# Two buffers for the routed down weights and for the shared experts' gate and up weights

## The chip, the cores and the metric

One Trainium2 chip, of which the program uses one core. The core has five engines that run side by side: TensorE (PE in the rows; PEld are its weight loads), VectorE (DVE), ScalarE (ACT), GpSimd (POOL) and SyncE (SP), which here issues nearly all transfers. Each engine takes its instructions in the order in which they stand, and waits at semaphores for the others. The metric is the device time of one execution in microseconds (us).

## The reference, cut to what matters

A layer norm feeds two branches, whose product is added to the input: `x + s * silu(f)`. The branch `s` is a selective state space model over 2 x 2048 tokens of width 512 with 64 states a channel; `f` is a mixture of experts, in which each token goes to two of 16 routed experts and to both shared experts.

```python
def step(h, inp):                       # one token, all 512 channels and 64 states
    dt, b, xt, c = inp
    h = jnp.exp(dt[..., None] * A) * h + dt[..., None] * b[:, None, :] * xt[..., None]
    return h, jnp.einsum('bdn,bn->bd', h, c)

y = gelu(x @ g + gb) * (x @ w1 + b1)    # one expert: gate and up ...
out = y @ w2 + b2                       # ... and down
f = x + shared(x) + sum_over_top2(weight * routed(x))
```

All is in float32.

## The kernel before

The 4096 tokens are cut into 8 chunks of 512. **Phase one** (to about 228 us) normalizes, projects and routes all chunks. It uses the projection weights `xpw_sb`, and per chunk the tiles `drT` (the input of the step size's projection) and `bcT` (B and C of the state space model). **Phase two** (to about 3260 us) runs the recurrence, chunk by chunk, in 64 steps each, one for each state: ScalarE makes `dA = exp(...)` for four groups of 128 channels, VectorE scans each group along the 512 tokens (`h`, line 1097), TensorE transposes the result to tokens x channels (`hT`), and ScalarE (`ch`, line 862) and VectorE (`yacc`, line 1107) multiply it by C and add it up. GpSimd multiplies the scan's other input `dbx`. At the **end** the rows of the experts are gathered and the branches are joined.

The experts run in the gaps of phase two on TensorE. Tokens are sorted by expert into 80 blocks of 128; a block belongs to one expert, and up to 10 blocks are worked in a chunk. A block's pieces of work ("turns") are `tok` (transpose its tokens), `rgate` (gate and up product, weights `wgu`), `hid` (transpose the hidden layer) and `rdown` (down product, weights `wd`, line 1286). The shared experts have, for each chunk, `gate` and `up` (weights `sw`, line 1297, two halves of the hidden layer for each of two experts) and `sdown`. The down products of a block stand one chunk behind its `rgate`; the last chunk works its own as well, 20 in all.

The order is written out by hand in three tables: `FIRST` for the first chunk, `USUAL` for chunks 1 to 6 and `FINAL` for the last. A step has three slots for turns on TensorE; a row of the table gives the slots that are left empty ahead of a turn, the pieces in a slot, and the turn. In `USUAL`, `rdown` of block 4 stands one step behind that of block 3, `rdown` of block 6 one step behind that of block 5, and `up` of shared expert 1 begins in the slot behind `up` of shared expert 0:

```python
(0, 1, "rdown", 3), (0, 1, "hid", 4), (0, 1, "rdown", 4), ...
(0, 1, "up", 0, 1), (0, 1, "up", 1, 0), (1, 4, "up", 1, 1), (1, 1, "rdown", 5), (0, 1, "hid", 6), (1, 1, "rdown", 6),
```

All turns share one PSUM bank `ffn` (the rows call it `FP`). When a turn has filled it (`bank_filled`), ScalarE or VectorE copies it out at its own place in that engine's order (`bank_freed`), and only then may the next turn begin. The result of `rdown` is copied by ScalarE into the one buffer `yo` (line 814), which SyncE stores to `y_scratch` (line 535); ScalarE's next copy waits for that store to have landed (`yo_out`).

SyncE's order follows from the same tables. In every step it loads a row of B for a later step (`bbc`, line 496), waiting for GpSimd's `dbx`, and then does the tasks of that step. One step behind an `rdown` it waits for the product to be done and loads the next block's down weights into `wd` (line 488, 512 KB); one step later it stores `yo`. One step behind the second half of a `gate` or an `up` it loads the next of the four shared weights into `sw` (line 492, 512 KB). TensorE waits for `wd_in` or `sw_in` before the first piece of a turn.

Of the kernel before, what the change touches and what calls it, by code (L numbers as in the profile page):

```python
# [25 lines left out]
ACT = mybir.ActivationFunctionType  # L26
AX = mybir.AxisListType.X

P = 128
DIM = 512  # L30
# [168 lines left out]
def build(nc, x, xpw, dtw, wa, ow, cols, a_log, ew, eb, ebr, eb2, eye, tri, iota, mask, tokid, out):  # L199
# [17 lines left out]
    with ExitStack() as ctx:  # L217
        def sb(name, shape, dt=F32):
            return ctx.enter_context(nc.sbuf_tensor(name, shape, dt))
# [30 lines left out]
        wgu = sb("wgu", [P, 2, G, F])  # L250
        wd = sb("wd", [P, FT, DIM])
        sw = sb("sw", [P, G, F])
        brow = sb("brow", [1, 2 * F])
# [8 lines left out]
        rstd = sb("rstd", [P, TS])  # L262
        drT = sb("drT", [P, T])
        bcT = sb("bcT", [2 * NS, T])
        cc = sb("cc", [P, TILES, NS])
# [131 lines left out]
        f_out, s_out = sem("f_out"), sem("s_out")  # L397
        gate_in, up_in, wd_in, sw_in = sem("gate_in"), sem("up_in"), sem("wd_in"), sem("sw_in")
        xg_in = sem("xg_in")
# [30 lines left out]
        def _(sp):  # L430
# [56 lines left out]
            def load_wd(v):  # L487
                sp.dma_start(wd[:], ew[bass.ds(expert(v), 1), :, 2 * G * F:].rearrange("o p (k d) -> (o p) k d", k=FT))\
                    .then_inc(wd_in, 16)

            def load_shared(e, half):
                sp.dma_start(sw[:], ew[E + e, :, half * G * F:(half + 1) * G * F].rearrange("p (k f) -> p k f", k=G))\
                    .then_inc(sw_in, 16)

# [19 lines left out]
            load_gate_up(0)  # L514
            load_wd(0)
            load_shared(0, 0)

            def task(c, what):
# [6 lines left out]
                elif kind == "wd":  # L525
                    turn = what[1:]
                    if (c, turn) in ORD and block_of(turn, c) + 1 < BLOCKS:
                        sp.wait_ge(bank_filled, ORD[c, turn] + 1)
                        load_wd(block_of(turn, c) + 1)
                elif kind == "yo":  # L530
                    turn = what[1:]
                    if (c, turn) in ORD:
                        v = block_of(turn, c)
                        sp.wait_ge(bank_freed, ORD[c, turn] + 1)
                        sp.dma_start(y_dram[v * P:(v + 1) * P, :], yo[:]).then_inc(yo_out, 16)
                elif kind in ("gate", "up"):
                    e = what[1]
                    if (c, kind, e) != (CHUNKS - 1, "up", SH - 1):
                        sp.wait_ge(bank_filled, ORD[c, what] + 1)
                        load_shared((e + 1) % SH, (kind == "up") ^ (e == SH - 1))  # L540
                elif kind == "f" and c:
                    sp.wait_ge(bank_freed, ORD[c - 1, ("sdown", TS - 1)] + 1)
                    sp.dma_start(f_v[c], xn0[:]).then_inc(f_out, 16)
                elif kind == "xT":
                    sp.wait_ge(bank_filled, ORD[c, ("y",) if c else ("list",)] + 1)
                    sp.dma_start(x0T[:], xt_dram[c]).then_inc(xT_in, 16)
                elif kind == "xn":
                    if c:
                        sp.wait_ge(f_out, c * 16)
                    else:  # L550
                        sp.wait_ge(bank_filled, ORD[c, ("list",)] + 1)
                    sp.dma_start(xn0[:], xn_v[c]).then_inc(n_in, 16)
                elif kind == "s" and c:
                    sp.wait_ge(bank_freed, ORD[c, ("s", TS - 1)] + 1)
                    sp.dma_start(s_v[c], s_sb[:]).then_inc(s_out, 16)
# [74 lines left out]
            sp.wait_ge(up_in, BLOCKS * 32)  # L630
            sp.wait_ge(wd_in, BLOCKS * 16)
            sp.wait_ge(sw_in, CHUNKS * 2 * SH * 16)

# [94 lines left out]
        def _(act):  # L728
# [22 lines left out]
            def projected(c, p):  # L751
# [3 lines left out]
                act.wait_ge(p1_pe, c * 4 + 2)  # L755
                act.activation(drT[:], hT[0][:], ACT.Copy).then_inc(p1_act, 1)
                act.wait_ge(p1_pe, c * 4 + 3)
                act.wait_ge(bt_out, c * 16 + HEAD)
                act.activation(bcT[:], hT[1][:], ACT.Copy).then_inc(p1_act, 1)

# [409 lines left out]
        def _(pe):  # L1170
# [20 lines left out]
            def projections(c, p):  # L1191
# [14 lines left out]
                for g in range(G):  # L1206
                    pe.matmul(pre_bank[g][:], dtw_sb[:, g * P:(g + 1) * P], drT[:], start=True, stop=True)\
                        .then_inc(pre_done, 1)
# [33 lines left out]
            def part(c, turn, k):  # L1242
# [40 lines left out]
                elif kind == "rdown":  # L1283
                    if k == 0:
                        pe.wait_ge(wd_in, block_of(turn, c) * 16 + 16)
                    op = pe.matmul(ffn[:], hidrT[:, k, :], wd[:, k, :], start=(k == 0), stop=last)  # L1286
                elif kind == "s":
# [4 lines left out]
                elif kind in ("gate", "up"):  # L1292
                    e, f = at
                    if k == 0 and f == 0:
                        pe.wait_ge(xT_in, c * 16 + 16)
                        pe.wait_ge(sw_in, (c * 2 * SH + (kind == "up") * SH + e + 1) * 16)
                    op = pe.matmul(ffn[:], sw[:, k, f * P:(f + 1) * P], x0T[:, k, :], start=(k == 0), stop=last)  # L1297
                else:
# [128 lines left out]
```

## Time and profile before

| | |
|---|---|
| median of 3 runs | 3394.86 us (3393.84 to 3396.75) |
| the profiled execution | 3395.43 us |
| its span, first to last instruction | 3393.6 us |
| VectorE, TensorE, ScalarE, GpSimd busy | 3078.6, 2988.5, 2736.9, 2646.1 us |
| phase two | about 236 to 3260 us |
| loads of `wd`; of `sw` | 80; 32 |

All durations below are from the profiled execution, and its own time stands over the span by 1.8 us. An engine's idle time is put down to what ended it. What an idle time is worth depends on whether an engine that has no time to spare stood because of it, so the idle times of several engines are read beside each other.

### The profile page before, as it was taken

Reading aid. Unit: us, or ns where it says so; the run is one execution under the profiler, and the core shown is the slowest. Engines: PE = TensorE matmul, PEld = TensorE weight load, DVE = VectorE, ACT = ScalarE, POOL = GpSimd, SP = SyncE. Lnnn points to the kernel's source line nnn. Section 1 sums busy time; section 2 is a strip of 40 time slices with the busy share of each in tenths; the row PEclk is TensorE's granted clock in tenths of the full one; section 3 lists DMA queues with packets and bytes.
Section 4 is the critical chain, followed back from the end, with each engine's and each line's share of the span. In section 5 each row is a group of like instructions: output and inputs, shape, how many; then the busy total and the mean of one; then the engine's idle time right before and its main releaser. Section 6 shows DMA issues by size and latency. Waiting matters only on the chain.

```text
span 3393.6 us, 54600 instructions
## 1 busy us (share of the span) xinstructions
PE 2988.5 (88%) x18212; PEld 2177.1 (64%) x18212; DVE 3078.6 (91%) x3083; ACT 2736.9 (81%) x4795; POOL 2646.1 (78%) x1286
## 2 busy tenths in 40 slices
PE   7948899998999899998999899998999899889850
PEld 4637666676677667776677666776777666666640
DVE  6889999998999899998999899998999899879866
ACT  5858888888889878988888878987898888778751
POOL 1138878897889778987888788987888788778765
PEclk8969999999999999999999999999999999999985
DMA  5653322533353334433353334443353234434379
GB/s 195 241 189 107 106 85 94 168 102 102 112 168 128 106 100 146 149 116 99 120 182 102 103 105 145 148 125 100 122 168 115 93 105 155 134 116 139 94 248 356
DMA packets 188838, 465.47 MB, mean 137 GB/s; under 512 B 19757, under 2 KB 20269, under 8 KB 184339
## 3 DMA queue, kind: packets, MB, share of 16 engines
q1 hardware_dynamic: 177043, 424.29, 38.4%
q0 software_dynamic: 11520, 37.76, 3.4%
q8 instruction: 143, 2.34, 0.3%
q14 instruction: 132, 1.08, 0.1%
HBM read 383.32 MB, written 78.65 MB: 136 GB/s over the span
## 4 chain that ended last, share of the span: by engine, by line
PE 57%; DVE 17%; issue 9%; ACT 7%; DMA 6%; POOL 4%; SPq 1%; DVEq 0%; POOLq 0%; ACTq 0%
PE hT L1322 13%; DVE h L1097 11%; PE hT L1328 9%; PE FP L1277 7%; PE FP L1297 5%; PE hT L1344 5%; PE FP L1328 4%; ACT ch L862 3%; PE FP L1286 3%; PE FP L1304 3%; DMA wd<-in_ew 2%; PE FP L1291 2%; PE FP L1275 2%; POOL dbx L662 2%; ACT dA L856 1%
## 5 line engine op out<-in xcount | busy, mean ns | idle before, releaser
L662 POOL TENSOR_TENSOR dbx<-spl,bbc 128x1024 f32<-128x1024 f32 x1024 | 2405.9, 2369 | 471.4 <-DVE h L1097 448.0
L1097 DVE TENSOR_TENSOR_SCAN h<-dA,state,dbx 128x512 f32<-128x512 f32 x2048 | 2472.6, 1263 | 93.8 <-ACT dA L856 87.7
L856 ACT ACTIVATE dA<-sp,A 128x512 f32<-128x512 f32 x2048 | 1405.9, 688 | 228.8 <-DVE h L1097 222.4
L862 ACT ACTIVATE ch<-hT,cc 128x512 f32<-128x512 f32 x1536 | 1042.9, 679 | 201.7 <-PE hT L1322 90.3
L1322 PE MATMUL hT<-eye_sb,h 128*128 128x128 f32 x6144 | 944.5, 277 | 39.2 <-ACT ch L862 31.0
L1322 PEld LDWEIGHTS hT<-eye_sb,h 128*128 128x128 f32 x6144 | 730.9, 142 | 260.6 <-ACT ch L862 201.1
L1328 PEld LDWEIGHTS hT<-eye_sb,ch 128*128 128x128 f32 x4096 | 475.1, 142 | 363.6 <-ACT ch L862 179.5
L1328 PE MATMUL hT<-eye_sb,ch 128*128 128x128 f32 x4096 | 576.2, 279 | 95.4 <-ACT ch L862 94.5
L1107 DVE SCALAR_TENSOR_TENSOR yacc<-hT,cc,yacc 128x512 f32<-128x512 f32 x504 | 372.2, 739 | 100.3 <-PE hT L1322 98.9
L1344 PE MATMUL hT<-eye_sb,h 128*128 128x128 f32 x2048 | 347.3, 280 | 51.2 <-DVE h L1097 46.7
L1277 PE MATMUL FP<-wgu,xgT 128*128 128x512 f32 x640 | 319.5, 602 | 0.0
L1328 PE MATMUL FP<-eye_sb,ch 128*128 128x128 f32 x2048 | 312.5, 276 | 0.0
L1344 PEld LDWEIGHTS hT<-eye_sb,h 128*128 128x128 f32 x2048 | 249.2, 142 | 90.7 <-DVE h L1097 50.1
L1297 PE MATMUL FP<-x0T,sw 128*128 128x512 f32 x512 | 253.0, 602 | 19.1 <-DMA sw<-in_ew 14.9
L1328 PEld LDWEIGHTS FP<-eye_sb,ch 128*128 128x128 f32 x2048 | 244.4, 143 | 0.0
L1286 PE MATMUL FP<-wd,hidrT 128*128 128x512 f32 x320 | 163.6, 620 | 33.1 <-DMA wd<-in_ew 31.4
L1277 PEld LDWEIGHTS FP<-wgu,xgT 128*128 128x128 f32 x640 | 103.0, 191 | 68.3 <-issue 68.3
L1304 PE MATMUL FP<-swd,hid 128*128 128x512 f32 x256 | 127.2, 599 | 0.0
L1297 PEld LDWEIGHTS FP<-x0T,sw 128*128 128x128 f32 x512 | 85.0, 194 | 62.3 <-issue 56.7
L1291 PE MATMUL FP<-ow_sb,zT 128*128 128x512 f32 x224 | 112.1, 606 | 5.2 <-ACT xgT L809 5.2
L641 POOL TENSOR_SCALAR veps<-mv 128x4 f32<-128x4 f32 x16 | 3.6, 224 | 144.8 <-DVE mv L941 144.8
L884 ACT ACTIVATE state<-h 128x4 f32<-128x4 f32 x512 | 102.5, 200 | 0.0
(205 smaller groups left out, 1874.4 us busy)
## 6 DMA issues: line engine op xcount, KB each, us to landing
bbc<-bt_scratch SPq DMA_DIRECT2D x512, 256.0 KB, 3.9
wgu<-in_ew SPq DMA_DIRECT2D x160, 512.0 KB, 3.8
wd<-in_ew SPq DMA_DIRECT2D x80, 512.0 KB, 3.9
y_scratch<-yo SPq DMA_DIRECT2D x80, 256.0 KB, 4.5
sw<-in_ew SPq DMA_DIRECT2D x32, 512.0 KB, 3.6
h<-in_x SPq DMA_DIRECT2D x8, 1024.0 KB, 9.3
spl<-u_scratch SPq DMA_DIRECT2D x32, 256.0 KB, 3.7
sp<-d_scratch SPq DMA_DIRECT2D x32, 256.0 KB, 3.6
```

What stands on the lines that cost most here:

```text
L662: pool.tensor_tensor(dbx[:, k % 2, at, :], spl[:, at, :], bbc[:, k, :].unsqueeze(1).to_broadcast([P, 2, T]), ALU.mult).then_inc(dbx_done, 1)
L856: act.activation(dA[g % 2][:], sp[:, g, :], ACT.Exp, scale=A[:, g, n % NS:n % NS + 1])\
L862: act.activation(ch[:, s - 1, :], hT[0 if s == 3 else s - 1][:], ACT.Copy, scale=cc[:, c * TS + s, q:q + 1]).then_inc(ch_done, 1)
L1097: dve.tensor_tensor_scan(h[:, n % 2, g, :], dA[g % 2][:], dbx[:, n % 2, g, :], state[:, g, begin:begin + 1], ALU.mult, ALU.add).then_inc(s ...
L1107: dve.scalar_tensor_tensor(y, hT[1][:], weight, y, ALU.mult, ALU.add).then_inc(y_done, 1)
L1277: op = pe.matmul(ffn[:].rearrange("p (a f) -> p a f", a=2), xgT[:, k - 1, :], wgu[:, :, k - 1, :], start=False, stop=last)
L1286: op = pe.matmul(ffn[:], hidrT[:, k, :], wd[:, k, :], start=(k == 0), stop=last)
L1297: op = pe.matmul(ffn[:], sw[:, k, f * P:(f + 1) * P], x0T[:, k, :], start=(k == 0), stop=last)
L1304: op = pe.matmul(ffn[:], hid[:, e, f, rows], swd[e][:, f, :], start=False, stop=last)
L1322: last = pe.transpose(to[:, g * P:(g + 1) * P], hb[:, g, s * P:(s + 1) * P], eye_sb[:])
L1328: last = pe.matmul(acc[s][:, g * P:(g + 1) * P], ch[:, s - 1, g * P:(g + 1) * P], eye_sb[:], start=(at % NS == 0 and g == 0), stop=(at % N ...
L1344: last = pe.transpose(hT[0][:, g * P:(g + 1) * P], hb[:, g, 3 * P:4 * P], eye_sb[:])
```

## The change

`wd` and `sw` become pairs. The second `wd` is the memory of `xpw_sb`, the second `sw` that of `drT` and `bcT`, which are put together into one tile `drbc`; phase one alone uses these. Block v uses `wd[v % 2]`, and behind the `rdown` of block v the weights of block v + 2 are loaded instead of v + 1. Shared expert e uses `sw[e]`: behind its `gate` its `up` is loaded, behind its `up` its `gate` of the next chunk. Each buffer has a semaphore of its own. At the start of phase two both buffers of each pair are filled. TensorE's, VectorE's, ScalarE's and GpSimd's instructions stand in the same order as before.

```diff
--- before.py
+++ after.py
@@ -248,8 +248,9 @@
         nhalf = sb("nhalf", [P, TS])
 
         wgu = sb("wgu", [P, 2, G, F])
-        wd = sb("wd", [P, FT, DIM])
-        sw = sb("sw", [P, G, F])
+        wd = sb("wd", [P, FT, DIM]), xpw_sb[:].rearrange("p g r -> p (g r)").rearrange("p (k d) -> p k d", k=FT)
+        drbc = sb("drbc", [P, 2, T])
+        sw = sb("sw", [P, G, F]), drbc[:].rearrange("p a t -> p (a t)").rearrange("p (k f) -> p k f", k=G)
         brow = sb("brow", [1, 2 * F])
 
         xn0 = sb("xn0", [P, TS, DIM])
@@ -260,8 +261,7 @@
         mv = sb("mv", [P, TS, 2])
         veps = sb("veps", [P, TS])
         rstd = sb("rstd", [P, TS])
-        drT = sb("drT", [P, T])
-        bcT = sb("bcT", [2 * NS, T])
+        drT, bcT = drbc[:, 0, :], drbc[:, 1, :]
         cc = sb("cc", [P, TILES, NS])
         sp = sb("sp", [P, G, T])
         spl = sb("spl", [P, G, T])
@@ -395,7 +395,7 @@
         dmat_done = sem("dmat_done")
         xT_in = sem("xT_in")
         f_out, s_out = sem("f_out"), sem("s_out")
-        gate_in, up_in, wd_in, sw_in = sem("gate_in"), sem("up_in"), sem("wd_in"), sem("sw_in")
+        gate_in, up_in, wd_in, sw_in = sem("gate_in"), sem("up_in"), [sem(f"wd_in{i}") for i in range(2)], [sem(f"sw_in{i}") for i in range(SH)]
         xg_in = sem("xg_in")
         yo_out = sem("yo_out")
         bank_filled = sem("bank_filled")
@@ -485,12 +485,12 @@
                 sp.dma_start(brow[:], ebr[bass.ds(i, 1), :]).then_inc(up_in, 16)
 
             def load_wd(v):
-                sp.dma_start(wd[:], ew[bass.ds(expert(v), 1), :, 2 * G * F:].rearrange("o p (k d) -> (o p) k d", k=FT))\
-                    .then_inc(wd_in, 16)
+                sp.dma_start(wd[v % 2][:], ew[bass.ds(expert(v), 1), :, 2 * G * F:].rearrange("o p (k d) -> (o p) k d", k=FT))\
+                    .then_inc(wd_in[v % 2], 16)
 
             def load_shared(e, half):
-                sp.dma_start(sw[:], ew[E + e, :, half * G * F:(half + 1) * G * F].rearrange("p (k f) -> p k f", k=G))\
-                    .then_inc(sw_in, 16)
+                sp.dma_start(sw[e][:], ew[E + e, :, half * G * F:(half + 1) * G * F].rearrange("p (k f) -> p k f", k=G))\
+                    .then_inc(sw_in[e], 16)
 
             def load_b(row, j):
                 sp.dma_start(bbc[:, j, :], bt_dram[row, :].partition_broadcast(P)).then_inc(b_in[j], 16)
@@ -512,8 +512,10 @@
                 load_b(j, j)
             sp.wait_ge(be_done, 1)
             load_gate_up(0)
-            load_wd(0)
-            load_shared(0, 0)
+            for i in range(2):
+                load_wd(i)
+            for i in range(SH):
+                load_shared(i, 0)
 
             def task(c, what):
                 kind = what[0]
@@ -524,9 +526,9 @@
                         load_gate_up(v)
                 elif kind == "wd":
                     turn = what[1:]
-                    if (c, turn) in ORD and block_of(turn, c) + 1 < BLOCKS:
+                    if (c, turn) in ORD and block_of(turn, c) + 2 < BLOCKS:
                         sp.wait_ge(bank_filled, ORD[c, turn] + 1)
-                        load_wd(block_of(turn, c) + 1)
+                        load_wd(block_of(turn, c) + 2)
                 elif kind == "yo":
                     turn = what[1:]
                     if (c, turn) in ORD:
@@ -535,9 +537,9 @@
                         sp.dma_start(y_dram[v * P:(v + 1) * P, :], yo[:]).then_inc(yo_out, 16)
                 elif kind in ("gate", "up"):
                     e = what[1]
-                    if (c, kind, e) != (CHUNKS - 1, "up", SH - 1):
+                    if (c, kind) != (CHUNKS - 1, "up"):
                         sp.wait_ge(bank_filled, ORD[c, what] + 1)
-                        load_shared((e + 1) % SH, (kind == "up") ^ (e == SH - 1))
+                        load_shared(e, kind == "gate")
                 elif kind == "f" and c:
                     sp.wait_ge(bank_freed, ORD[c - 1, ("sdown", TS - 1)] + 1)
                     sp.dma_start(f_v[c], xn0[:]).then_inc(f_out, 16)
@@ -628,8 +630,9 @@
             sp.wait_ge(xg_in, BLOCKS * 16)
             sp.wait_ge(gate_in, BLOCKS * 16)
             sp.wait_ge(up_in, BLOCKS * 32)
-            sp.wait_ge(wd_in, BLOCKS * 16)
-            sp.wait_ge(sw_in, CHUNKS * 2 * SH * 16)
+            for i in range(2):
+                sp.wait_ge(wd_in[i], BLOCKS // 2 * 16)
+                sp.wait_ge(sw_in[i], CHUNKS * 2 * 16)
 
 
         @block.gpsimd
@@ -753,10 +756,10 @@
                 act.activation(aff[:, bass.ds(c * TS, TS), :], hT[3][:, 0:TS * E].rearrange("p (s e) -> p s e", s=TS),
                                ACT.Exp, scale=-1.0).then_inc(p1_act, 1)
                 act.wait_ge(p1_pe, c * 4 + 2)
-                act.activation(drT[:], hT[0][:], ACT.Copy).then_inc(p1_act, 1)
+                act.activation(drT, hT[0][:], ACT.Copy).then_inc(p1_act, 1)
                 act.wait_ge(p1_pe, c * 4 + 3)
                 act.wait_ge(bt_out, c * 16 + HEAD)
-                act.activation(bcT[:], hT[1][:], ACT.Copy).then_inc(p1_act, 1)
+                act.activation(bcT, hT[1][:], ACT.Copy).then_inc(p1_act, 1)
 
                 act.wait_ge(du_out[p], (c - p) * 16 + HEAD)
                 for g in range(G):
@@ -1204,7 +1207,7 @@
                     last.then_inc(p1_pe, 1)
                 pe.wait_ge(p1_act, c * 3 + 5)
                 for g in range(G):
-                    pe.matmul(pre_bank[g][:], dtw_sb[:, g * P:(g + 1) * P], drT[:], start=True, stop=True)\
+                    pe.matmul(pre_bank[g][:], dtw_sb[:, g * P:(g + 1) * P], drT, start=True, stop=True)\
                         .then_inc(pre_done, 1)
                 pe.wait_ge(p1_act, c * 3 + 6)
                 for s in range(TS):
@@ -1282,8 +1285,8 @@
                         op = pe.transpose(ffn[:, f * P:(f + 1) * P], hidr[:, f * P:(f + 1) * P], eye_sb[:])
                 elif kind == "rdown":
                     if k == 0:
-                        pe.wait_ge(wd_in, block_of(turn, c) * 16 + 16)
-                    op = pe.matmul(ffn[:], hidrT[:, k, :], wd[:, k, :], start=(k == 0), stop=last)
+                        pe.wait_ge(wd_in[block_of(turn, c) % 2], block_of(turn, c) // 2 * 16 + 16)
+                    op = pe.matmul(ffn[:], hidrT[:, k, :], wd[block_of(turn, c) % 2][:, k, :], start=(k == 0), stop=last)
                 elif kind == "s":
                     if k == 0:
                         pe.wait_ge(ycopy_done, c * NA)
@@ -1293,8 +1296,8 @@
                     e, f = at
                     if k == 0 and f == 0:
                         pe.wait_ge(xT_in, c * 16 + 16)
-                        pe.wait_ge(sw_in, (c * 2 * SH + (kind == "up") * SH + e + 1) * 16)
-                    op = pe.matmul(ffn[:], sw[:, k, f * P:(f + 1) * P], x0T[:, k, :], start=(k == 0), stop=last)
+                        pe.wait_ge(sw_in[e], (c * 2 + (kind == "up") + 1) * 16)
+                    op = pe.matmul(ffn[:], sw[e][:, k, f * P:(f + 1) * P], x0T[:, k, :], start=(k == 0), stop=last)
                 else:
                     rows = slice(at[0] * P, (at[0] + 1) * P)
                     if k == 0:
```

SyncE at the start of phase two, before (`be_u` holds the expert of each block; the last row is the next steps' loads of B):

```order
L485 DMA brow<-in_ebr 1x512
L478 TENSOR_LOAD be_u
L478 ISA x2
L488 ISA
L488 DMA wd<-in_ew 128x1024
L492 DMA sw<-in_ew 128x1024
L496 DMA bbc<-bt_scratch 128x512 x7
```

and with the change, where `xpw_sb` is the second `wd` and `drbc` the second `sw`:

```order
L485 DMA brow<-in_ebr 1x512
L478 TENSOR_LOAD be_u
L478 ISA x2
L488 ISA
L488 DMA wd<-in_ew 128x1024
L478 TENSOR_LOAD be_u
L478 ISA x2
L488 ISA
L488 DMA xpw_sb<-in_ew 128x1024
L492 DMA sw<-in_ew 128x1024
L492 DMA drbc<-in_ew 128x1024
L496 DMA bbc<-bt_scratch 128x512 x7
```

One expert number and two loads more stand ahead of the first load of B that waits for GpSimd.

SyncE in chunk 1 behind the `rdown` of blocks 3 and 4, before:

```order
L488 DMA wd<-in_ew 128x1024
L496 DMA bbc<-bt_scratch 128x512
L535 DMA y_scratch<-yo 128x512
L478 TENSOR_LOAD be_u
L478 ISA x2
L488 ISA
L488 DMA wd<-in_ew 128x1024
L496 DMA bbc<-bt_scratch 128x512
L535 DMA y_scratch<-yo 128x512
L496 DMA bbc<-bt_scratch 128x512
L492 DMA sw<-in_ew 128x1024
```

and with the change:

```order
L488 DMA xpw_sb<-in_ew 128x1024
L496 DMA bbc<-bt_scratch 128x512
L537 DMA y_scratch<-yo 128x512
L478 TENSOR_LOAD be_u
L478 ISA x2
L488 ISA
L488 DMA wd<-in_ew 128x1024
L496 DMA bbc<-bt_scratch 128x512
L537 DMA y_scratch<-yo 128x512
L496 DMA bbc<-bt_scratch 128x512
L492 DMA drbc<-in_ew 128x1024
```

The rows stand at the same places. The first load now brings the weights of block 5 and no longer those of block 4, the second those of block 6, and the last the `up` half of expert 1 and no longer that of expert 0.

## Rows read from the trace of the kernel before

**Rows 1.** The page, parts 1 and 4: busy shares; the chain that ended last.

```profile
PE 2988.5 (88%) x18212; PEld 2177.1 (64%) x18212; DVE 3078.6 (91%) x3083; ACT 2736.9 (81%) x4795; POOL 2646.1 (78%) x1286
...
PE 57%; DVE 17%; issue 9%; ACT 7%; DMA 6%; POOL 4%; SPq 1%; DVEq 0%; POOLq 0%; ACTq 0%
```

**Rows 2.** Busy time by engine, seven chunks of phase two together.

```profile
sum 2653.00, PE 2472.87 PEld 1807.47 DVE 2468.94 ACT 2255.21 POOL 2216.95; mean PE 353.27 PEld 258.21 DVE 352.71 ACT 322.17 POOL 316.71
```

**Rows 3.** Waits of the span: who, for whom, us, times, longest us.

```profile
DVE yacc L1107 <- PE hT L1322: 98.9, 172, 6.4
...
PE FP L1286 <- DMA wd<-in_ew: 31.4, 18, 3.6
...
PE FP L1297 <- DMA sw<-in_ew: 14.9, 8, 2.3
```

**Rows 4.** Idle time of TensorE until `wd` and `sw`, 607:2845: us, times.

```profile
  DMA wd<-in_ew: 19.3, 12
...
  DMA sw<-in_ew: 12.2, 6
```

**Rows 5.** Timeline, `rdown` of block 4, chunk 2: start, us, engine, line, [idle <-releaser].

```profile
1148.01 0.35 SPq L488 DMA_DIRECT2D wd<-in_ew  x1
...
1148.88 0.43 SPq L535 DMA_DIRECT2D y_scratch<-yo  x1
...
1152.57 1.96 PE L1286 MATMUL FP<-wd,hidrT 128*128 128x512 f32 x4 [1.85 <-DMA wd<-in_ew]
...
1154.56 0.60 ACT L814 ACTIVATE yo<-FP 128x512 f32<-128x512 f32 x1 [1.83 <-PE FP L1286]
...
1155.87 0.69 ACT L862 ACTIVATE ch<-hT,cc 128x512 f32<-128x512 f32 x1
...
1156.31 0.75 DVE L1107 SCALAR_TENSOR_TENSOR yacc<-hT,cc,yacc 128x512 f32<-128x512 f32 x1 [1.97 <-PE hT L1322]
...
1156.97 0.60 PE L1322 MATMUL hT<-eye_sb,h 128*128 128x128 f32 x4
```

**Rows 6.** Tile `yo` from 1148.5 to 1149.5: the landing of that one store.

```profile
DMA to landing us min/median/max: 4.9/4.9/4.9
```

**Rows 7.** Timeline, `rdown` of block 4, chunks 4 and 6, TensorE and VectorE.

```profile
1897.30 2.69 PE L1286 MATMUL FP<-wd,hidrT 128*128 128x512 f32 x3 [2.06 <-DMA wd<-in_ew]
...
1902.74 0.75 DVE L1107 SCALAR_TENSOR_TENSOR yacc<-hT,cc,yacc 128x512 f32<-128x512 f32 x1 [3.87 <-PE hT L1322]
...
2640.37 1.96 PE L1286 MATMUL FP<-wd,hidrT 128*128 128x512 f32 x4 [1.44 <-DMA wd<-in_ew]
...
2644.11 0.75 DVE L1107 SCALAR_TENSOR_TENSOR yacc<-hT,cc,yacc 128x512 f32<-128x512 f32 x1 [1.55 <-PE hT L1322]
```

**Rows 8.** Behind three of 26 waits: stretch, us, busy by engine, clock, DMA share, GB/s.

```profile
835.60:841.60 6.00, 6.00 (x22) 4.02 (x23) 2.97 (x4) 3.15 (x5) 3.12 (x2) 0.72 0.12 44
...
1152.60:1158.60 6.00, 6.00 (x35) 4.34 (x36) 4.04 (x5) 3.67 (x8) 3.24 (x3) 1.00 0.36 100
...
3196.10:3202.10 6.00, 6.00 (x20) 4.48 (x21) 0.51 (x1) 1.36 (x3) 1.45 (x1) 0.56 0.05 17
```

**Rows 9.** Timeline, `up` of shared expert 1, chunk 1, TensorE and VectorE.

```profile
835.59 1.67 PE L1297 MATMUL FP<-x0T,sw 128*128 128x512 f32 x2 [2.26 <-DMA sw<-in_ew]
...
839.46 1.28 DVE L1097 TENSOR_TENSOR_SCAN h<-dA,state,dbx 128x512 f32<-128x512 f32 x1 [2.60 <-ACT dA L856]
```

**Rows 10.** Timeline, `rdown` of block 6, chunks 1, 3 and 6.

```profile
864.41 0.75 DVE L1107 SCALAR_TENSOR_TENSOR yacc<-hT,cc,yacc 128x512 f32<-128x512 f32 x1 [2.75 <-PE hT L1322]
...
1605.69 1.10 PE L1286 MATMUL FP<-wd,hidrT 128*128 128x512 f32 x2 [1.01 <-DMA wd<-in_ew]
...
1608.58 0.75 DVE L1107 SCALAR_TENSOR_TENSOR yacc<-hT,cc,yacc 128x512 f32<-128x512 f32 x1 [0.28 <-PE hT L1322]
...
2727.95 0.75 DVE L1107 SCALAR_TENSOR_TENSOR yacc<-hT,cc,yacc 128x512 f32<-128x512 f32 x1 [3.81 <-PE hT L1322]
```

**Rows 11.** Timeline of SyncE at the start of phase two.

```profile
238.17 29.75 SPq L496 DMA_DIRECT2D bbc<-bt_scratch  x7
```

## The prediction

> **What bounds the kernel now.** The page first. VectorE is busy 91% of the span, TensorE 88%, and the chain that ended last runs through TensorE for 57% and through transfers for 6% [rows 1]. Neither engine alone is the limit: in the seven chunks from 607 to 3260 us VectorE works 2469 of 2653 us [rows 2], so it idles 26 us a chunk although it has work in every step. The list of waits says on whom: its running sum `yacc` waited 98.9 us for TensorE [rows 3]. So TensorE's own waits come next. The change can touch two of them, `wd` with 31.4 us in 18 waits and `sw` with 14.9 us in 8 [rows 3]. Together 46.3 us, 1.4% of the span. The windowed views of the two tiles place them: 12 of the `wd` waits (19.3 us) and 6 of the `sw` waits (12.2 us) lie in chunks 1 to 6, two and one a chunk [rows 4]. By subtraction the six other `wd` waits, all in the last chunk, hold 12.1 us, and the two other `sw` waits 2.7: 2.3 in the last chunk, 0.4 in the first.
>
> The three places of a usual chunk can be read from the table `USUAL`. Place A is the down product of block 4, one step behind that of block 3; place S is `up` of shared expert 1, directly behind `up` of expert 0; place B is block 6 behind block 5. Each has one buffer, and its load is issued only when the product before has read it. In the timeline of A in chunk 2 the load leaves at 1148.01 and TensorE stands 1.85 us until 1152.57; 3.7 us on, VectorE stands 1.97 us for TensorE [rows 5].
>
> **Part by part.** *The waits.* With two buffers the load that A, S or B needs is issued one use earlier, a step of over 5 us or far more, and a load lands within 4 to 5 us of its issue (at A it left at 1148.01 and ended the wait at 1152.57 [rows 5]). All 26 waits go.
>
> *What a wait costs VectorE.* At A the two idle times move together: TensorE 1.85 and VectorE 1.97 in chunk 2 [rows 5], 1.44 and 1.55 in chunk 6 [rows 7]. VectorE's is 0.1 longer both times, so there is no slack between them and each us of wait is a us of the chain. The exception, 2.06 and 3.87 in chunk 4 [rows 7], shows a second cost: after that wait TensorE ran at the lower clock. In stretches of 6 us behind the 26 waits the granted clock is 1.00 behind 15 (A in chunk 2 is one) and lower behind 11, first at 835.60 with 0.72, last at 3196.10 with 0.56 [rows 8]. That is 1.2 GHz for part of the stretch. The work lost is (1 - 0.72) x 6 = 1.7 us for each of ten and (1 - 0.56) x 6 = 2.6 us for the last: 19 us that go with the waits.
>
> *Place A, six chunks:* 8.8 us of waits and one lower clock, 1.7: 10.5 us.
>
> *Place S, six chunks:* 12.2 us of waits and five lower clocks, 8.4: 20.6 us. In chunk 1 TensorE waits 2.26, runs slow, and VectorE stands 2.60 at its next scan, with smaller gaps after it [rows 9].
>
> *Place B, six chunks:* 10.5 us of waits and two lower clocks would be 13.9. But here there is cover: in chunk 3 TensorE waits 1.01 and VectorE only 0.28 [rows 10]. So 0.73 of each is hidden, and VectorE's own idle is the gain: six waits, 2.75 in the first chunk, 3.81 in the last [rows 10], 9.3 together. If TensorE can use the lead that it then has, at most those 0.7 each, 4.2 more; I take none, since its next transposes need the scans.
>
> *Last chunk:* 12.1 + 2.3 of waits, and three lower clocks, 1.7 + 1.7 + 2.6: 20.4 us. *First chunk:* 0.4.
>
> *What is late next: the store of `yo`.* The product's result leaves through one buffer `yo`, and ScalarE may refill it only when the store before has landed. At A in chunk 2 the store is issued at 1148.88 [rows 5] and lands 4.9 us later [rows 6], at 1153.78; ScalarE's copy stood at 1154.56 [rows 5]. So 0.78 us are free, and the copy, which would now be wanted 1.85 earlier, is held for 1.07. Behind it on ScalarE are the next exponential and the weighted copy `ch` at 1155.87 [rows 5], for which TensorE's transposes at 1156.97 wait [rows 5]. Copy, exponential and `ch` without a pause take some 0.5 + 0.65 + 0.69 = 1.84 by the starts in that timeline, so `ch` ends at 1153.78 + 1.84, about 1155.6, where TensorE would be at 1156.97 - 1.85, about 1155.1. So 0.5 of the 1.85 stays lost: a hold costs what it has beyond some 0.55 us. With the same margin of 0.8 the waits of chunks 1, 3 and 5 cost nothing, chunk 6 loses 0.1 and chunk 4, with wait and clock 3.7, an estimated 0.9 because its store has that much longer to land: 1.5 us over the six. In the last chunk three waits come with a lower clock, so that the copy is wanted 3.5 us and more earlier; I take 1 us for each, 3 us, as in chunk 4. At B and S I take nothing: S has no store, and B's product has the 0.7 of cover.
>
> *Costs.* At the start of phase two SyncE issues two more loads and reads one more expert number, under 2 us; its next instruction there waits until 238.17 anyway [rows 11], and `wd` and `sw` are first read far later. Everywhere else it issues the same number of loads behind the same waits, so no queue is moved. `drT` and `bcT` only change address: 0.
>
> *Sum.* 0.4 + (10.5 - 1.5) + 20.6 + 9.3 + (20.4 - 3) = 56.7 us. The profiled execution took 3395.4 us (the median of the runs is 3394.9, so no correction): 3395.4 - 56.7 = 3338.7, say **3339 us**, 1.7% less. Bounds: without any hold and with the lead at B used, 61.2 + 4.2 = 65, or 3330. If the clock gave nothing back, 56.7 - 19.4 = 37, or 3358.
>
> **The rivals.** *1. The store of `yo` takes over.* If every hold costs in full, a `wd` wait gives only the margin of 0.8 at A and in the last chunk, 12 x 0.8 = 9.6; S, B and the two odd `sw` waits stay (20.6 + 9.3 + 2.7): 42, or 3353 us. For it: the margin is that small. Against it: the slack of 0.55 worked out above.
>
> *2. The clock falls anyway.* The lower stretches have another cause and move elsewhere: 3358 us. For it: only 11 of 26 waits are followed by one. Against it: they stand right behind the longer waits, and the engine idled before each.
>
> *3. VectorE is the limit and nothing comes back:* 3395 us. For it: 91% busy. Against it: the pairs of idle times in [rows 5, 7] have the same size. The Trainium skill (Perfetto Trace Analysis, Identifying the Most-Contended Engine) would have the engine with the highest occupancy optimized first, which here is VectorE, and not TensorE's waits; by that rule the time stays near 3395. The trace disagrees so far as VectorE's gaps behind these waits are TensorE's.
>
> *4. Slower, by the same store.* Both loads and stores share SyncE's queue, and a store is issued just behind a `wd` load. If its landing became x us longer than the 4.9 of [rows 6], ScalarE would stand at the 18 close pairs for x less the margin of 0.8: a cost of 18 (x - 0.8), against the 23.3 that S and the odd `sw` waits give in any case. Above x = 2.1 the gain is gone, from x = 2.5 the kernel is slower by over 0.2%, and at x = 3 it takes 3395 + 40 - 23 = 3412 us. Against it: no transfer becomes larger, and none but S's moves.
>
> That the change does not do what it says is hardly open: order and semaphores show the load for two blocks on at each old place.
>
> **How the numbers follow.** Forecast 0.82 (3330 to 3348), rival 1 0.08 (3353), rival 2 0.05 (3358), rival 3 0.02, rival 4 0.03. The range, 3330 to 3354, holds the first two and leaves out rival 2's end. 0.2% is 6.8 us, about what a measurement of this kernel can tell from no change. Faster 0.95, within 0.02, slower 0.03.
>
> **What would show it.** In the profile after: no wait of `FP` for `wd` or `sw`; VectorE's `yacc` waits for TensorE down from 98.9 by some 35 to 45 us, those for ScalarE's `dA` by some 10 to 15; granted clock 1.00 at A, S and B; usual chunks of about 366 us instead of 371 to 375, the last about 398 instead of 415; a new wait of ScalarE's `yo` for its store of about 1 us at A. Waits of TensorE for `ch` grown by as much as `wd` and `sw` lost would make the forecast wrong, as would ScalarE standing at `yo` for 2 us and more.

## The result, and the profile after

| | before | after |
|---|---|---|
| median | 3395.81 us (3393.84 to 3397.79, 4 runs) | 3338.43 us (3335.67 to 3340.58, 4 runs) |
| span of the profiled execution | 3393.6 us | 3334.9 us |

The ratio is 0.9831 with a 95% interval of 0.9814 to 0.9848: 57.4 us less, against 56.7 forecast. The forecast time was 3339. A line of TensorE, VectorE or ScalarE has a number 3 higher in after than in before, and SyncE's store of `yo` one 2 higher; in the experiments the shift is up to 7.

The page of the changed kernel, busy shares and the chain that ended last, as in [rows 1]:

```profile
PE 2970.3 (89%) x18212; PEld 2164.4 (65%) x18212; DVE 3076.1 (92%) x3083; ACT 2734.8 (82%) x4795; POOL 2645.1 (79%) x1286
...
PE 55%; DVE 19%; issue 10%; ACT 8%; DMA 4%; POOL 4%; SPq 1%; DVEq 0%; POOLq 0%; ACTq 0%
```

Every engine does the same instructions for about the same time; only the idle time between them is shorter. TensorE's busy time fell by 18 us with no instruction fewer; with that goes the mean granted clock, which rose from 0.956 to 0.962, so that less of the work ran at the lower clock. The chain's share of transfers fell from 6% to 4%. The seven chunks from 610 to 3202 us together, as in [rows 2]:

```profile
sum 2592.00, PE 2452.05 PEld 1791.25 DVE 2466.01 ACT 2252.54 POOL 2216.69; mean PE 350.29 PEld 255.89 DVE 352.29 ACT 321.79 POOL 316.67
```

VectorE works 2466 us as before, in 2592 instead of 2653: it idles 18 us a chunk instead of 26. The list of waits of the changed kernel says which idle time went (who, for whom, us, times, longest), as in [rows 3]:

```profile
PE hT L1331 <- ACT ch L865: 96.3, 130, 3.5
...
DVE h L1100 <- ACT dA L859: 73.7, 43, 6.5
...
DVE yacc L1110 <- PE hT L1325: 55.8, 148, 5.9
...
ACT yo L817 <- DMA y_scratch<-yo: 11.3, 11, 2.6
```

and two lines of the kernel before that [rows 3] leaves out:

```profile
PE hT L1328 <- ACT ch L862: 94.5, 121, 3.5
...
DVE h L1097 <- ACT dA L856: 87.7, 50, 6.5
```

`yacc` waits 55.8 us for TensorE instead of 98.9. There is no wait of `FP` for a `wd` or `sw` transfer any more. TensorE's wait for `ch` is 96.3 against 94.5, so what it lost at the weights did not come back there. ScalarE's wait for the store of `yo` is new.

To see where the 58.7 us of the span went, take each step from the start of its first scan to that of the next, in both traces, and subtract. The sums by place, in us, with two experiments that are told below beside them (steps at which two executions differ without a cause in the change are in them too):

| | forecast | changed kernel | `wd` doubled alone | `sw` doubled alone |
|---|---|---|---|---|
| first chunk | 0.4 | 0.1 | -0.2 | -0.1 |
| place A, chunks 1 to 6 | 9.0 | 9.2 | 8.8 | 0.3 |
| place S, chunks 1 to 6 | 20.6 | 22.0 | 3.6 | 22.0 |
| place B, chunks 1 to 6 | 9.3 | 11.2 | 11.2 | 1.0 |
| other steps of chunks 1 to 6 | 0 | 0.7 | 1.9 | 0.9 |
| last chunk | 17.4 | 16.9 | 13.8 | 3.0 |
| **phase two** | **56.7** | **59.9** | **39.1** | **27.0** |

Phase two began 3.0 us later than in the execution of before (238.8 against 235.9) and what follows it took 1.8 less, which makes 58.7. Usual chunks last 365.3 to 366.3 us and the last 398.1, as the forecast's 366 and 398.

Place S in chunk 1 of the changed kernel, TensorE and VectorE, where [rows 9] showed 2.26 and 2.60 of idle time (start, us, engine, line, form):

```profile
837.39 1.88 PE L1300 MATMUL FP<-x0T,drbc 128*128 128x512 f32 x4
...
842.59 3.62 DVE L1100 TENSOR_TENSOR_SCAN h<-dA,state,dbx 128x512 f32<-128x512 f32 x3
```

and two stretches of 6 us, behind S and at the chunk's `gelu` step (us, busy by engine, granted clock, DMA share, GB/s), to be read beside [rows 8]:

```profile
837.00:843.00 6.00, 6.00 (x40) 4.47 (x38) 5.99 (x7) 4.91 (x9) 4.69 (x2) 1.00 0.14 53
...
809.32:815.32 6.00, 5.35 (x28) 4.44 (x28) 5.61 (x6) 4.63 (x9) 2.77 (x2) 0.72 0.11 39
```

Neither engine idles at S, and the clock is 1.00 there, where before it was 0.72. The one stretch at the lower clock that each usual chunk keeps is at `gelu`; the change doesn't touch it.

Place A in chunk 2 of the changed kernel, to be read beside [rows 5]:

```profile
1143.15 0.36 SPq L488 DMA_DIRECT2D xpw_sb<-in_ew  x1
...
1144.32 0.42 SPq L537 DMA_DIRECT2D y_scratch<-yo  x1
...
1145.36 1.88 PE L1289 MATMUL FP<-wd,hidrT 128*128 128x512 f32 x4
...
1148.42 0.60 ACT L817 ACTIVATE yo<-FP 128x512 f32<-128x512 f32 x1 [0.88 <-DMA y_scratch<-yo]
...
1149.71 5.18 DVE L1100 TENSOR_TENSOR_SCAN h<-dA,state,dbx 128x512 f32<-128x512 f32 x4
...
1155.29 0.75 DVE L1110 SCALAR_TENSOR_TENSOR yacc<-hT,cc,yacc 128x512 f32<-128x512 f32 x1 [0.40 <-PE hT L1325]
```

The load goes into the other buffer, the product begins without a wait, and ScalarE's copy is then held 0.88 us until the store has landed. The four scans behind it take 5.18 us instead of the 4.80 of four scans that nothing holds (the last experiment but one shows them), and `yacc` waits 0.40.

### The profile page after: what moved, and what is told of

Read it like the earlier page. It is cut to its first block, busy times and chain, and to the rows that moved or that the text cites. A ratio compares the mean times of both kernels' runs of the same rounds, so it can differ in the third digit from the quotient of the medians.

```text
span 3334.9 us, 54601 instructions
## 1 busy us (share of the span) xinstructions
PE 2970.3 (89%) x18212; PEld 2164.4 (65%) x18212; DVE 3076.1 (92%) x3083; ACT 2734.8 (82%) x4795; POOL 2645.1 (79%) x1286
## 4 chain that ended last, share of the span: by engine, by line
PE 55%; DVE 19%; issue 10%; ACT 8%; DMA 4%; POOL 4%; SPq 1%; DVEq 0%; POOLq 0%; ACTq 0%
DVE h L1100 13%; PE hT L1325 13%; PE hT L1331 9%; PE FP L1280 7%; PE FP L1300 5%; PE hT L1347 5%; PE FP L1331 4%; ACT ch L865 4%; PE FP L1307 3%; PE FP L1294 2%; PE FP L1278 2%; POOL dbx L665 2%; PE FP L1289 2%; DVE yacc L1110 2%; ACT dA L859 1%
## 5 line engine op out<-in xcount | busy, mean ns | idle before, releaser
L1100 DVE TENSOR_TENSOR_SCAN h<-dA,state,dbx 128x512 f32<-128x512 f32 x2048 | 2472.9, 1263 | 80.0 <-ACT dA L859 73.7
L1331 PE MATMUL hT<-eye_sb,ch 128*128 128x128 f32 x4096 | 574.9, 278 | 97.1 <-ACT ch L865 96.3
L1110 DVE SCALAR_TENSOR_TENSOR yacc<-hT,cc,yacc 128x512 f32<-128x512 f32 x504 | 371.7, 738 | 57.0 <-PE hT L1325 55.8
L1347 PE MATMUL hT<-eye_sb,h 128*128 128x128 f32 x2048 | 348.2, 280 | 51.5 <-DVE h L1100 46.7
L1300 PE MATMUL FP<-x0T,sw 128*128 128x512 f32 x256 | 126.2, 596 | 4.1 <-ACT xgT L812 4.1
L1300 PE MATMUL FP<-x0T,drbc 128*128 128x512 f32 x256 | 123.5, 595 | 0.3 <-ACT yo L817 0.2
L1278 PE MATMUL FP<-brow,ones_sb 1*128 1x512 f32 x160 | 90.2, 643 | 5.8 <-DMA brow<-in_ebr 5.8
```

The source lines that it names most:

```text
L1100: dve.tensor_tensor_scan(h[:, n % 2, g, :], dA[g % 2][:], dbx[:, n % 2, g, :], state[:, g, begin:begin + 1], ALU.mult, ALU.add).then_inc(s ...
L1110: dve.scalar_tensor_tensor(y, hT[1][:], weight, y, ALU.mult, ALU.add).then_inc(y_done, 1)
L1300: op = pe.matmul(ffn[:], sw[e][:, k, f * P:(f + 1) * P], x0T[:, k, :], start=(k == 0), stop=last)
L1331: last = pe.matmul(acc[s][:, g * P:(g + 1) * P], ch[:, s - 1, g * P:(g + 1) * P], eye_sb[:], start=(at % NS == 0 and g == 0), stop=(at % N ...
L1347: last = pe.transpose(hT[0][:, g * P:(g + 1) * P], hb[:, g, 3 * P:4 * P], eye_sb[:])
```

## The experiments

The first four kernels were compared with runs of the kernel before that have a median of 3390.13 us (15 runs), the other three with runs that have 3389.95 (9 runs).

**The parts alone.** *wd_only* takes `sw` back to one buffer and leaves the rest of the change:

```diff
-        sw = sb("sw", [P, G, F]), drbc[:].rearrange("p a t -> p (a t)").rearrange("p (k f) -> p k f", k=G)
+        sw = sb("sw", [P, G, F])
...
-                    if (c, kind) != (CHUNKS - 1, "up"):
+                    if (c, kind, e) != (CHUNKS - 1, "up", SH - 1):
                         sp.wait_ge(bank_filled, ORD[c, what] + 1)
-                        load_shared(e, kind == "gate")
+                        load_shared((e + 1) % SH, (kind == "up") ^ (e == SH - 1))
```

> Only the routed down weights get their second buffer; the shared weights keep one. Forecast theory (every wait is a piece of the chain, terms add up): places A and B of chunks 1 to 6 and the last chunk's wd waits come back, 9.0 + 9.3 + (12.1 + 6.0 - 3) = 33.4 us, from the trace after rather 9.2 + 11.2 + 14.3 = 34.7; so 3360 to 3363 us, ratio 0.990. The sw waits stay at about 15 us in 8, place S with its lower clocks as before, and the hold of ScalarE's yo at A is there. Rival (VectorE's cover: the waits of one kind are hidden behind those of the other): below 20 us, over 3375.

Measured: 3360.76 us, ratio 0.9903 (0.9887 to 0.9920). Its list of waits:

```profile
DVE yacc L1109 <- PE hT L1324: 62.7, 150, 6.3
...
PE FP L1299 <- DMA sw<-in_ew: 14.9, 8, 2.4
```

*sw_only* takes `wd` back in the same way:

```diff
-        wd = sb("wd", [P, FT, DIM]), xpw_sb[:].rearrange("p g r -> p (g r)").rearrange("p (k d) -> p k d", k=FT)
+        wd = sb("wd", [P, FT, DIM])
...
-                    if (c, turn) in ORD and block_of(turn, c) + 2 < BLOCKS:
+                    if (c, turn) in ORD and block_of(turn, c) + 1 < BLOCKS:
                         sp.wait_ge(bank_filled, ORD[c, turn] + 1)
-                        load_wd(block_of(turn, c) + 2)
+                        load_wd(block_of(turn, c) + 1)
```

> Only the shared experts' weights get their second buffer; the down weights keep one. Forecast theory: 0.4 + 20.6 + 2.3 = 23.3 us, from the trace after 24 to 25 (rows at S 21.9, last chunk 2.6); so 3371 to 3373 us, ratio 0.993. The wd waits stay at about 31 us in 18. Together with the run of the down weights alone the gains add up to that of the whole change, 57 us, within 4. Rival (gains overlap): the two gains together exceed 57 by over 8 us, or stay under it by over 8.

Measured: 3371.84 us, ratio 0.9939 (0.9922 to 0.9955). Its list of waits:

```profile
DVE yacc L1109 <- PE hT L1324: 89.6, 163, 6.3
...
PE FP L1288 <- DMA wd<-in_ew: 31.7, 19, 3.3
```

Both times and both ratios came out as expected; the sum of the gains did not. The kernel before was faster beside these runs, and in medians 29.4 and 18.3 us make 47.7: 9.3 short of 57, where a difference of 4 was allowed, and over 8, as the rival by which gains overlap had it. The ratios can't tell: 0.97% and 0.61%, each known to about 0.17, make 1.58%, and the whole measured 1.69% here and 1.46% in *again* below. The steps can. In each run the untouched tile waits as long as before. A and B give 8.8 and 11.2 us with `wd` alone, 9.2 and 11.2 with both; S gives 22.0 with `sw` alone and with both; the last chunk's 13.8 and 3.0 make its 16.9. So A and B belong to `wd`, S to `sw`, the last chunk to both, and by place the gains do not overlap. The 3.6 us at S without a second `sw` are two of its waits that were not followed by a lower clock in that execution.

**The placement alone.** *layout* is the kernel before with `drT` and `bcT` put together, and nothing else:

```diff
+        drbc = sb("drbc", [P, 2, T])
...
-        drT = sb("drT", [P, T])
-        bcT = sb("bcT", [2 * NS, T])
+        drT, bcT = drbc[:, 0, :], drbc[:, 1, :]
```

> Nothing of the buffering: one buffer of each, but drT and bcT are put together into drbc at the place that they have with the change. Forecast theory: addresses cost nothing, 3395 to 3397 us, ratio 1.000, and phase two begins at 235 to 239 us as the spread of phase one has it. Rival (the 3 us by which phase two began later in the profile after come from the new place of drT and bcT): first scan at about 239 us, 3399 us.

Measured: 3389.23 us, ratio 0.9991 (0.9980 to 1.0002), no change, and phase two began at 237.9 us, as expected. Its waits stand as in [rows 3]:

```profile
DVE yacc L1107 <- PE hT L1322: 97.3, 174, 6.6
...
PE FP L1286 <- DMA wd<-in_ew: 30.1, 19, 3.5
...
PE FP L1297 <- DMA sw<-in_ew: 15.4, 8, 2.4
```

**Wait or clock.** *filled* is the kernel before, with two matmuls (four in the rows) at place S ahead of the wait for `sw`, in chunks 1 to 6:

```diff
+                        if kind == "up" and e == SH - 1 and 0 < c < LAST:
+                            for g in range(2):
+                                pe.matmul(ffn[:], ow_sb[:, g, 0:P], x0T[:, g, :], start=True, stop=True)
                         pe.wait_ge(sw_in, (c * 2 * SH + (kind == "up") * SH + e + 1) * 16)
```

> The kernel before, one buffer of each, with two extra matmuls of 512 columns at place S of chunks 1 to 6, put ahead of the wait for sw; they write the bank that the turn then overwrites, and nothing reads them. The load leaves and lands as before, so TensorE goes on at the same moment, but it stood for some 0.2 to 0.6 us instead of 1.85 to 2.27. Forecast theory (after a wait TensorE runs at the lower clock and that is a cost of its own, five times 1.7 us at S): the granted clock behind S is 1.00 in all six chunks, 8 us come back although no wait of the chain is shorter, 3387 to 3389 us. Rival 2 (the clock falls anyway): the clock behind S stays at about 0.72 in most chunks and the time at 3395 to 3397.

Measured: 3381.48 us, ratio 0.9969 (0.9953 to 0.9985), 8.7 us less than the kernel before in medians. Place S in chunk 1, TensorE and VectorE:

```profile
836.20 1.88 PE L1298 MATMUL FP<-x0T,ow_sb 128*128 128x512 f32 x4
...
838.27 1.12 PE L1300 MATMUL FP<-x0T,sw 128*128 128x512 f32 x2 [0.18 <-DMA sw<-in_ew]
...
841.17 2.63 DVE L1097 TENSOR_TENSOR_SCAN h<-dA,state,dbx 128x512 f32<-128x512 f32 x2 [1.26 <-ACT dA L856]
```

and the 6 us behind that wait:

```profile
838.80:844.80 6.00, 6.00 (x36) 4.24 (x35) 4.26 (x4) 4.18 (x8) 4.63 (x2) 1.00 0.15 37
```

The weights come at about the same time as before, and TensorE can do nothing useful until they are there. But the engine is not idle meanwhile, the clock behind the wait is 1.00 in all six chunks (0.72 before in five of them), and in chunk 1 VectorE stands 1.26 us at its scan instead of 2.60. The steps at S gained 2.01, 1.95, 1.42, 0.06, 1.65 and 1.78 us, 8.9 together. A small part of that is not the clock: counted from the end of the product before, the first product with the new weights began 0.36, 0.30, 0.08, 0.01 and 0.14 us earlier in chunks 1, 2, 4, 5 and 6, and 0.23 later in chunk 3. Without that difference each of five chunks gains 1.64 or 1.65 us, 8.2 together, where the prediction put 8.4 on five lower clocks, and chunk 4, the one that had none before, gains nothing. So the lower clock is a cost of its own that follows from the idle wait, and rival 2, by which it falls anyway, is out. What the second buffer gives on top, 22.0 - 8.2 = 13.8 us, is the wait itself. That execution also gained 6.1 us at B, 4.3 in the last chunk and 1.9 at A, where the kernel is unchanged: not every idle wait is followed by a lower clock, and which are differs between executions. So the verdict rests on the five places of S and on the ratio.

**Is `yo` what is late next?** Three kernels ran side by side. *again* is the changed kernel once more.

> The changed kernel once more, beside the two that build on it: 57 us under the kernel before, ratio 0.983. The start of phase two, 238.8 us in its first profile and 235.9 in that of before, lies anywhere between 235 and 242 us; which stretches run at the lower clock at the gelu steps may differ.

Measured: 3338.41 us, ratio 0.9854 (0.9839 to 0.9869). The time is that of the first comparison (3338.43); the gain in medians is 51.5 us and not 57, since the kernel before was 5.9 us faster here. Its line for ScalarE's wait at the store of `yo`, 11 holds as before:

```profile
ACT yo L817 <- DMA y_scratch<-yo: 9.9, 11, 2.0
```

*yo_two* adds a second buffer for `yo`, in the memory of `dtw_sb` that phase one alone uses, each with a semaphore:

```diff
+        yo2 = yo, dtw_sb
...
-                        sp.dma_start(y_dram[v * P:(v + 1) * P, :], yo[:]).then_inc(yo_out, 16)
+                        sp.dma_start(y_dram[v * P:(v + 1) * P, :], yo2[v % 2][:]).then_inc(yo_out[v % 2], 16)
...
-                    act.wait_ge(yo_out, block_of(turn, c) * 16 + HEAD)
-                    act.activation(yo[:], ffn[:], ACT.Copy).then_inc(bank_freed, 1)
+                    v = block_of(turn, c)
+                    act.wait_ge(yo_out[v % 2], v // 2 * 16 + HEAD)
+                    act.activation(yo2[v % 2][:], ffn[:], ACT.Copy).then_inc(bank_freed, 1)
```

> The changed kernel with a second buffer for yo, in the memory of dtw_sb that phase one alone uses, and a semaphore for each. Forecast theory (ScalarE's hold at yo costs what it has beyond some 0.55 us): the 11 waits of ScalarE's yo for its store, 11.3 us in the profile after, go; place A gives 1.3 to 1.5 us over six chunks (the step behind it back from 5.89 to 5.64), the last chunk some 3: 4 to 5 us under the changed kernel, ratio to the kernel before 0.9815 to 0.982. If every hold costs in full: 11 us. If the holds are covered by other work: 0.

Measured: **3329.58 us** (3328.30 to 3335.11), ratio 0.9831 (0.9818 to 0.9844): the fastest of all, 8.8 us under *again* in medians, where 4 to 5 were forecast. The intervals of the two ratios still touch, but its slowest run lies below the fastest of *again* (3335.56). Place A in chunk 2:

```profile
1141.72 0.42 SPq L538 DMA_DIRECT2D y_scratch<-dtw_sb  x1
...
1144.88 0.58 ACT L821 ACTIVATE yo<-FP 128x512 f32<-128x512 f32 x1
...
1147.11 4.80 DVE L1104 TENSOR_TENSOR_SCAN h<-dA,state,dbx 128x512 f32<-128x512 f32 x4
```

ScalarE copies while the other buffer's store is still on its way, with no idle time before the copy, and the four scans take 4.80 again. Step by step against *again*, the two steps at A gain 2.5 us over six chunks and the steps with holds in the last chunk 3.2: 5.7 us for 9.9 us of holds. So the hold was real, and about 0.58 of it counted in this pair of executions. At A all but 0.25 us of each hold counted: holds of 1.00, 0.89, 0.35, 0.69, 0.60 and 0.52 us gave 0.75, 0.63, 0.10, 0.44, 0.35 and 0.26. Only 4.2 us of the 6.3 us difference in span are in phase two, since two steps of the last chunk without a hold gained 1.1 and lost 1.7, with the granted clock over the two steps from there at 0.90 for 0.81 and at 0.80 for 0.89; the rest, and the rest of the 8.8, is a start of phase two 2.0 us earlier in that execution and what differs between executions anyway.

*yo_late* is the changed kernel with each store of `yo` issued one step later:

```diff
-                self.sp.setdefault(q + 2, []).append(("yo", *turn))
+                self.sp.setdefault(q + 3, []).append(("yo", *turn))
```

> The changed kernel with each store of yo issued one step, some 5.4 us, later, which is rival 4's mechanism (x = 5.4). By the forecast theory only the close pairs notice: six A and five of the last chunk, which already hold, 5.4 us each, 59 us, and six B, 5.4 less a margin of 1.4 to 1.8 (as rows after have it), 22 us, with up to 10 more for lower clocks behind the longer stops of TensorE: 3338 + 81, some 3419 us, so slower than the kernel before by 0.7%. ScalarE's waits for the store grow from 11 to over 80 us and it stands in 17 or 18 of them. By rival 4's own sum, 18 x (5.4 - 0.8) - 23 = 60 over the kernel before: 3455. If stores are covered: under 3345.

Measured: 3425.28 us (2 runs), ratio 1.0108 (1.0089 to 1.0126): 87 us slower than *again*. Its list of waits, and place A in chunk 2:

```profile
DVE h L1100 <- ACT dA L859: 139.7, 64, 8.3
...
ACT yo L817 <- DMA y_scratch<-yo: 68.9, 11, 8.0
```

```profile
1159.92 0.43 SPq L537 DMA_DIRECT2D y_scratch<-yo  x1
...
1164.86 0.60 ACT L817 ACTIVATE yo<-FP 128x512 f32<-128x512 f32 x1 [6.29 <-DMA y_scratch<-yo]
...
1165.51 2.07 PE L1300 MATMUL FP<-x0T,drbc 128*128 128x512 f32 x2 [5.50 <-ACT yo L817]
1166.07 2.57 DVE L1100 TENSOR_TENSOR_SCAN h<-dA,state,dbx 128x512 f32<-128x512 f32 x2 [5.25 <-ACT dA L859]
```

This is rival 4's mechanism at work: the copy waits for the landing, TensorE waits for the copy, `dA` stands behind the copy on ScalarE, and VectorE waits for `dA`. The total was near what was expected by luck, since two errors offset each other, and ScalarE stood 68.9 us in 11 waits, not over 80 in 17 or 18. The two steps at A lost 45.1 us over six chunks and the last chunk 43.9, more than expected; place B lost nothing, where 22 were expected. The timeline of B in chunk 1 shows why:

```profile
866.71 0.43 SPq L537 DMA_DIRECT2D y_scratch<-yo  x1
871.36 0.58 ACT L817 ACTIVATE yo<-FP 128x512 f32<-128x512 f32 x1
```

Tile `yo` of *yo_late* from 866.0 to 867.5, that one store:

```profile
DMA to landing us min/median/max: 4.3/4.3/4.3
```

It lands at 871.0, 0.3 us before the copy stands ready. A step later meant 1.9 us here (the store is issued 2.8 us behind its copy, 0.9 in the changed kernel), and with that the margin at B, 0.8 to 2.0 us in the six chunks of the changed kernel, was just enough: 0.1 to 1.0 us are left, helped by landings that were shorter here (4.3 us in chunk 1, 4.8 in the changed kernel). At A it meant 4.6 to 5.9 us in chunks 1 to 4.

## Why the prediction was right, step by step

*The waits go, and VectorE gets them.* Held. No `FP` waits for `wd` or `sw`; `yacc` went from 98.9 to 55.8, 43.1 less (35 to 45 forecast), and `h` for `dA` from 87.7 to 73.7, 14.0 less (10 to 15).

*The clock comes back.* Held, and *filled* isolates it at S: 8.2 us once the landings are allowed for, 8.4 in the sum. With it rival 2 (3358) falls.

*Place A, 9.0.* Measured 9.2, but the term came out by luck. With the hold gone as well, in *yo_two*, the place gives 11.9 us, so the waits and the lower clock were 1.4 more than the 10.5 of the sum: each wait is worth TensorE's idle time and 0.2 us more. The holds then cost 2.7 us and not 1.5, since at A a hold counts beyond 0.25 us and not beyond the 0.55 that was worked out. The two errors offset each other. The holds of ScalarE were 1.00, 0.88, 0.34, 0.70, 0.55 and 0.74 us; for chunk 2, 1.07 was worked out.

*Place S, 20.6.* Measured 22.0, and again 22.0 with `sw` doubled alone. The term was 1.4 us small, and in the waits, where it counted TensorE's idle time: chunk 4, which had no lower clock, gained 2.08 us for a wait of 1.85, and each of the other five 1.91 us more than its wait, of which the clock is 1.65. So each wait is worth some 0.2 to 0.3 us more than TensorE's idle time, as at A.

*Place B, 9.3, with the lead not used.* This term was too small: 11.2 us. The step with the wait gave 9.9, and the next one 1.3: VectorE's next wait for TensorE's transposes is 0.35 us there instead of 0.56, in each of the six chunks. In chunk 1, before and after:

```profile
870.44 0.75 DVE L1107 SCALAR_TENSOR_TENSOR yacc<-hT,cc,yacc 128x512 f32<-128x512 f32 x1 [0.56 <-PE hT L1322]
...
865.26 0.75 DVE L1110 SCALAR_TENSOR_TENSOR yacc<-hT,cc,yacc 128x512 f32<-128x512 f32 x1 [0.35 <-PE hT L1325]
```

So TensorE did use part of the lead that had been hidden before. The prediction took none of the 4.2 us that it bounded, for the reason that the next transposes need the scans; that reason failed, and about a third was there to be had.

*Last chunk, 17.4.* Measured 16.9, but with parts that the sum did not have: one step gained 2.3 and another lost 1.5 without a wait of either tile. Over the two steps from there the granted clock went from 0.81 to 0.89 and from 0.89 to 0.80; they are the same two steps that moved in *yo_two*. The hold in this chunk is the larger one, 7.1 us in five holds (3 us were taken off for it); *yo_two* gives back 3.2 us of the 5.9 in *again*. One of the five is 2.6 us long, and the prediction had named ScalarE standing at `yo` for 2 us and more as a sign that it is wrong. The sign came and the time held, because the holds of the chunk cost about what had been taken off for them.

*What is late next.* Named rightly: the store of `yo`, 11 holds with 11.3 us. Rival 1, every hold in full, was to leave 42 us; 57 came. The slack of 0.55 us in each hold, taken from one timeline, gives 4.5 us for the holds of *again* when each is counted beyond it (1.0 at A, 3.5 in the last chunk); *yo_two* measured 5.7 (2.5 and 3.2): at A the slack was 0.25.

*Rival 3, VectorE the limit.* It falls: 46.3 us of TensorE's waits were worth 57 us although VectorE was the most occupied at 91%. The Trainium skill (Perfetto Trace Analysis, Identifying the Most-Contended Engine) has the engine with the highest occupancy optimized first. The prediction took that to mean that TensorE's waits are left alone and the time stays; the rule does not say so, and the measurement does not speak against it. What came back was VectorE's own idle time, 26 us a chunk before and 18 after, and TensorE's waits were what ended it.

*Rival 4, a longer landing of the store.* It did not come: a load into the second buffer is issued in the same place, and the store of `yo` lands within 4.6 us in the median in the changed kernel, 4.5 in the kernel before. *yo_late* shows that the mechanism is real. Its count of 18 places was wrong: 11 holds, since B's copy has more margin than A's.

*The sum.* The mechanism was right, and the places are the ones named, but 56.7 against 57.4 is closer than the terms are. S and B came out 1.4 and 1.9 us larger, the last chunk 0.5 smaller, the two parts of A offset each other, and phase two as a whole gained 59.9, from which the later start of that execution took 3.0. *again* puts the gain of the same two kernels at 51.5 us (ratio 0.9854).

## What to carry to other kernels

A transfer's wait on an engine that isn't the most occupied is worth its full length where the next idle time on the busiest engine has the same size, and more where the TensorE clock was lower behind it: read the two idle times beside each other, and the granted clock behind the wait. Where VectorE's idle time was the shorter one, as at B, it was the better measure of the gain. When the wait is taken away, look at which single buffer on the same path is refilled next and how much margin its transfer has; here it was the output tile, and a second buffer for it in memory that is free by then gave some 6 us more.

## What the runs showed of the hardware that was not expected

Which waits are followed by the lower clock changes from execution to execution of the same order of work. *layout* has the waits of before, and against the profiled execution of before place S lost 1.8 us in chunk 4 and gained 1.7 in chunk 6, A gained 2.4 in chunk 4. At S of *layout* the granted clock behind a wait of 2.01 us in chunk 4 is 0.72 and behind one of 1.95 us in chunk 6 it is 1.00; before it was 1.00 behind 1.85 us and 0.72 behind 2.00. Runs of the kernel before spread from 3384.6 to 3402.2 us beside the experiments, those of *again* from 3335.6 to 3341.5. The Trainium skill (TensorE: Matmul & The Clock Gate, What's actually happening) calls the number of slow matmuls at the start of a kernel run-variable; no run here was read for that, and what varies here is which waits are followed by the lower clock.

Phase two begins at a different time in each execution: 235.9 us in before, 236.7 in *yo_two*, 238.8 in the changed kernel, 241.8 in *wd_only*. No run here tells its cause apart, and a single trace's span carries it.
